# A gated recurrence: keys and last queries in one stationary, masks from ScalarE, three pairs of update banks

**Trace summary.** How to read it: one execution, slowest core, us unless ns; L and a number is a source line. 1 busy time by engine, 2 the same in 40 slices (tenths; PEclk the granted TensorE clock), 3 DMA queues, 4 the chain that set the end, 5 groups by cost and what they waited for, 6 DMA issues and landing times. The chain is left out here.

```text
span 6783.9 us, 125972 instructions
## 1 busy us (share of the span) xinstructions
PE 4882.8 (72%) x37980; PEld 2475.9 (36%) x37980; DVE 4957.0 (73%) x7563; ACT 3397.4 (50%) x6470; POOL 4044.0 (60%) x3095
## 2 busy tenths in 40 slices
PE   5777777677774989677777777777777774767777
PEld 2333333255552333233333333333333333545554
DVE  7999999788995444377777777777777773348987
ACT  4555555333332566455555555555555553423333
POOL 4555555455552222288888888888888884545554
PEclk8888888888886999899999999999999996778888
DMA  0000000000002232301111111111111113310000
GB/s 13 7 6 6 6 8 6 13 10 12 12 8 73 75 87 81 113 19 27 27 27 27 27 27 27 27 27 27 27 27 27 27 27 72 88 40 13 12 10 9
DMA packets 564044, 204.88 MB, mean 30 GB/s; under 512 B 405848, under 2 KB 533018, under 8 KB 563226
## 3 DMA queue, kind: packets, MB, share of 16 engines
q1 hardware_dynamic: 561122, 193.24, 11.9%
q10 hardware_dynamic: 2304, 4.22, 0.2%
HBM read 109.20 MB, written 91.28 MB: 30 GB/s over the span
## 5 line engine op out<-in xcount | busy, mean ns | idle before, releaser
L1493 POOL TENSOR_TENSOR rc_faded<-rc_state,rc_dc 128x512 f32<-128x512 f32 x2048 | 2242.2, 1116 | 506.6 <-ACT rc_state L1579 500.5
L1552 DVE TENSOR_TENSOR rc_arg<-rc_faded,rc_ps 128x512 f32<-128x512 f32 x2048 | 1312.5, 682 | 695.2 <-PE rc_ps L1642 693.5
L1579 ACT ACTIVATE rc_state<-rc_arg 128x512 f32<-128x512 f32 x2048 | 1256.7, 630 | 1091.4 <-DVE rc_arg L1552 1091.4
L1642 PE MATMUL rc_ps<-rc_delta,rc_kt 32*128 32x256 f32 x8192 | 738.0, 429 | 740.6 <-DVE rc_delta L1533 728.9
L294 POOL TENSOR_TENSOR ss_prod<-ss_state,ss_c_all 128x512 f32<-128x512 f32 x512 | 659.1, 1298 | 541.4 <-ACT ss_c_all L317 290.4
L1642 PEld LDWEIGHTS rc_ps<-rc_delta,rc_kt 32*128 32x128 f32 x8192 | 327.8, 184 | 1200.3 <-DVE rc_arg L1552 1157.4
L682 POOL TENSOR_TENSOR f_pv<-f_s,f_v 128x2048 f32<-128x2048 f32 x128 | 576.4, 4503 | 250.5 <-ACT f_s L721 250.3
L1626 PE MATMUL rc_ps<-rc_state,rc_kb 128*32 128x256 f32 x8192 | 631.0, 384 | 47.9 <-issue 47.9
L947 PE MATMUL f_ps<-f_qk,f_ident 128*128 128x256 f32 x2048 | 568.7, 439 | 97.5 <-DVE f_qk L827 95.0
L1605 PE MATMUL rc_ps<-rc_state,rc_qb 128*32 128x256 f32 x8208 | 626.8, 382 | 1.6 <-ACT rc_ring L1566 1.6
L391 DVE TENSOR_TENSOR_SCAN ss_state<-ss_dA,ss_ps 128x512 f32<-128x512 f32 x512 | 619.2, 1212 | 0.5
(11 more groups left out here) (247 smaller groups left out, 8210.6 us busy)
## 6 DMA issues: line engine op xcount, KB each, us to landing
sq_d<-rc_ring SPq DMA_DIRECT2D x2048, 8.0 KB
rc_vc<-v_d SPq DMA_DIRECT2D x408, 64.0 KB, 2.2
v_d<-pr_parts SPq DMA_DIRECT2D x384, 64.0 KB
po_s<-sq_d SPq DMA_DIRECT2D x128, 128.0 KB, 3.3
rc_kc<-k_d SPq DMA_DIRECT2D x34, 256.0 KB, 2.7
rc_qc<-q_d SPq DMA_DIRECT2D x34, 256.0 KB, 3.1
rc_dc<-d_d SPq DMA_DIRECT2D x34, 256.0 KB, 3.6
f_xt<-x SPq DMA_DIRECT2D x32, 256.0 KB, 2.9
```

The costliest lines, as they stand in the source:

```text
L1493: pool.tensor_tensor(pair(faded, h, p).rearrange("p c (g v) -> p c g v", v=RV), pair(state[:, (s + 1) % 2, :, :], h, p).rearrange("p c (g ...
L1552: nc.vector.tensor_tensor(pair(arg, h, p), pair(faded, h, p), ps[:, 2 * p:2 * p + 2, half(h)], ALU.add).then_inc(arg_ready, 1)
L1579: act.activation(pair(state[:, s % 2, :, :], h, p), pair(arg, h, p), ACT.Tanh).then_inc(state_ready, 1)
L1642: last = nc.tensor.matmul(ps[:, c, half(h)], kt[32 * c:32 * c + 32, grp % 2, s % GRP, :], delta[32 * c:32 * c + 32, s % 2, half(h)], start ...
```

**Starting point.**

| what | value |
|---|---|
| median of 3 runs | 6782.26 us (6779.93 to 6784.28) |
| the profiled execution's own time | 6785.63 us |
| its span in the trace | 6783.9 us |
| fades of the recurrence, first to last start | 2878.6 to 5620.1 us |
| PE (TensorE) busy | 4882.8 us, 72% |
| DVE (VectorE) busy | 4957.0 us, 73% |
| ACT (ScalarE) busy | 3397.4 us, 50% |
| POOL (GpSimd) busy | 4044.0 us, 60% |

**Reference program.**

```
def step(S, inp):                                   # S: batch, head, 32, 64
    k_t, v_t, q_t, d_t = inp
    kn = k_t / (norm(k_t) + 1e-6)
    qn = q_t / (norm(q_t) + 1e-6)
    retrieved = einsum('bhnv,bhn->bhv', S, kn)
    delta = v_t - retrieved
    S = tanh(d_t[..., None, None] * S + kn[..., None] * delta[..., None, :])
    Sq = einsum('bhnv,bhn->bhv', S, qn)
    out = Sq * (Sq * sigmoid(Sq))
    return S, out
x = x + ssm(layernorm(x))                           # 1
x = x + ffn(layernorm(x))                           # 2
x = x + recurrent(layernorm(x))                     # 3, around the step above
x = x + ffn(layernorm(x))                           # 4
```

**Patch.** The state's columns are grouped by batch within each of two head groups, so that a stationary of 32 columns holds 16 keys (negated) and 16 queries, the latter of the step before. One set of four matmuls then gives retrieval and answers; the delta tile holds both, is masked by 1 or 0, has room for two blocks of eight steps and is what the stores read, so the answer matmuls, their PSUM bank, their copies and the ring are gone. The turned keys are multiplied by a column that is 0 in the query rows while ScalarE copies them. The masked keys and queries of a chunk of 16 steps are written by ScalarE in 20 activations, one in each half turn that has no copy of turned keys; VectorE writes none. Keys are turned two steps at a time, behind the retrieval, where before it was four steps at a time between answers and update. The two halves share one bank for values and retrieval, and the second piece of the update has a pair of banks for each half. The state has one buffer in place of two. Keys and queries are loaded a chunk ahead of decays and values.

```
-GRP = 4
+GRP = 2
...
-        kb, qb = sb("rc_kb", [P, 2, BLK, P]), sb("rc_qb", [P, 2, BLK, P])
-        state = sb("rc_state", [P, 2, NC, CW])
-        delta = sb("rc_delta", [P, 2, CW])
-        ring = sb("rc_ring", [P, 2, BLK, CW])
+        kq = sb("rc_kq", [P, SR, HH * TL, 2, J, J])
+        state = sb("rc_state", [P, HH, 2, PW])
+        delta = sb("rc_delta", [P, 2, BLK, HH, XW])
...
-        RB, QB, TB = 4, 6, 7
+        RB, TB = 6, 7
+        UB = ((0, 2), (0, 4))
...
         def _(dve):
...
+            def own_part(i, s, h):
+                slot = s // BLK % 2
+                if s % BLK == 0 and h == 0:
+                    dve.wait_ge(ring_out[slot], (i * (NB // 2) + s // BLK // 2) * (G * 16) + 16)
+                dve.wait_ge(r_ps, turn(i, s, h))
+                nc.vector.tensor_tensor(delta[:, slot, s % BLK, h, :].rearrange("p (g v) -> p g v", v=RV),
+                                        ps[:, RB, 0:XW].rearrange("p (g v) -> p g v", v=RV),
+                                        bc(own[:, :].unsqueeze(2), P, J, RV), ALU.mult).then_inc(delta_ready, 1)
+            def add(i, s, h, p):
+                dve.wait_ge(up_ps, piece(i, s, h, p))
+                dve.wait_ge(faded_ready, piece(i, s, h, p))
+                nc.vector.tensor_tensor(arg[:, h, p, :].rearrange("p (b w) -> p b w", b=2),
+                                        faded[:, h, p, :].rearrange("p (b w) -> p b w", b=2),
+                                        ps[:, UB[h][p]:UB[h][p] + 2, 0:XW], ALU.add).then_inc(arg_ready, 1)
...
-                        if s % BLK in (1, 2) and h == 0:
-                            last = build(kb, nb % 2, kc, nb % 2, par, neg_head, s % BLK - 1)
...
-                        if s % BLK in (3, 4) and h == 0:
-                            last = build(qb, nb % 2, qc, nb % 2, par, one_head, s % BLK - 3)
...
+                    own_part(i, s, 0)
+                    add(i, s, 0, 0)
+                    add(i, s, 0, 1)
+                    own_part(i, s, 1)
+                    add(i, s, 1, 0)
+                    add(i, s, 1, 1)
...
         def _(act):
+            def place_heads(a, par, j, first, n):
+                src, head = ((kc, neg_head), (qc, one_head))[a]
+                at = (par * TCH + a + first) % SR
+                return act.activation(kq[:, at:at + n, :, a, :, j],
+                                      src[:, par, :, first:first + n].rearrange("p (c m) t -> p t c m", m=J), ACT.Copy,
+                                      scale=head[:, j:j + 1])
...
                 for s in range(SR):
...
-                        copy_answer(i, s, h)
...
+                            act.activation(state[:, h, p, :], arg[:, h, p, :], ACT.Tanh).then_inc(state_ready, 1)
+                        if s % GRP == 1 and h == 0:
+                            act.wait_ge(kt_ps, i * GROUPS + grp + 2)
+                            copy_turned((grp + 1) % 2)
+                        elif n < BUILDS:
...
+                            build(par, n)
+                            n += 1
...
         def _(pe):
+            def retrieve(s, h):
+                for x in range(TL):
+                    last = nc.tensor.matmul(ps[32 * x:32 * x + 32, RB, 0:XW],
+                                            kq[:, s % SR, h * TL + x, :, :, :].rearrange("p a m j -> p (a m j)"),
+                                            state[:, h, x // 2, x % 2 * XW:(x % 2 + 1) * XW], start=False, stop=True,
+                                            skip_group_check=True)
+                last.then_inc(r_ps, 1)
...
-                        answer(i, s, h)
-                        if s % GRP == 0 and h == 0:
...
-                            turn_keys(n // 2 % 2, (n % 2) * GRP)
-                        pe.wait_ge(delta_ready, turn(i, s, h))
...
+                        pe.wait_ge(delta_ready, turn(i, s, h))
+                        pe.wait_ge(arg_ready, piece(i, s, 1, 0) if h == 0 else piece(i, s, 0, 0) + PIECES)
+                        update(s, h)
+                        s2, h2 = (s, 1) if h == 0 else (s + 1, 0)
...
+                        place_values(s2, h2)
+                        pe.wait_ge(state_ready, piece(i, s2, h2, 1))
+                        retrieve(s2, h2)
+                        if s % GRP == 0:
...
+                            turn_keys(s + GRP, h)
```

More of the change, by code:

```diff
@@ L1380, in recurrence @@
     NB = SR // BLK
-    LD = 16 * (3 + PARTS * NC)
     PC = P // NC
[L1383 to L1386, removed]
+    TL = 4
+    XW = B // TL * RV
+    PW = 2 * XW
+    PIECES = HH * 2
+    GROUPS = SR // GRP
+    KQ_LD, DV_LD = 16 * 2, 16 * (1 + PARTS * NC)
     with layer_scope(nc) as ctx:
@@ L1409, in recurrence, with turn, load_kq, load_dv @@
         r_ps, delta_ready, up_ps, faded_ready, arg_ready = sem("rc_r_ps"), sem("rc_delta_ready"), sem("rc_up_ps"), sem("rc_faded_ready"), sem("rc_arg_ready")
-        q_ps, q_copied = sem("rc_q_ps"), sem("rc_q_copied")
         ring_out = [sem("rc_ring_out0"), sem("rc_ring_out1")]
         block = ctx.enter_context(nc.Block())
[L1414 to L1419, removed]
+        def turn(i, s, h):
+            return i * (SR * HH) + s * HH + h + 1
         def piece(i, s, h, p):
-            return i * (SR * NPC) + s * NPC + h * PAIRS + p + 1
-        def turn(i, s, h):
-            return i * (SR * 2) + s * 2 + h + 1
+            return i * (SR * PIECES) + s * PIECES + h * 2 + p + 1
         @block.sync
         def _(sp):
-            def load(par, chunk, t0):
-                for dst, src in ((kc, k_d), (qc, q_d), (dc, d_d)):
-                    sp.dma_start(dst[:, par, :, :].rearrange("p g t -> p (g t)"), src[chunk]).then_inc(chunk_in[par], 16)
+            def load_kq(par, chunk):
+                for dst, src in ((kc, k_d), (qc, q_d)):
+                    sp.dma_start(dst[:, par, :, :].rearrange("p g t -> p (g t)"), src[chunk]).then_inc(kq_in[par], 16)
+            def load_dv(par, chunk, t0):
+                sp.dma_start(dc[:, par, :, :].rearrange("p g t -> p (g t)"), d_d[chunk]).then_inc(dv_in[par], 16)
                 for part in range(PARTS):
@@ L1437, in load @@
                         sp.dma_start(vc[part * PC:(part + 1) * PC, par, c, :, :],
-                                     v_d[part * HH + c * HH // NC, bass.ds(t0, TCH), r0:r0 + PC].rearrange("t r v -> r t v")).then_inc(chunk_in[par], 16)
+                                     v_d[part * HH + c * HH // NC, bass.ds(t0, TCH), r0:r0 + PC].rearrange("t r v -> r t v")).then_inc(dv_in[par], 16)
             def store(slot, t0, n):
[L1441 to L1445, removed]
+                for g in range(G):
+                    x, m = g % B // TL, g % TL
+                    row = 32 * x + 16 + J * m
+                    sp.dma_start(sq_d[J * g:J * g + J, bass.ds(t0, n), :],
+                                 delta[row:row + J, slot, 0:n, g // B, m * RV:(m + 1) * RV]).then_inc(ring_out[slot], 16)
             for par in range(2):
                 sp.sem_inc(ring_out[par], 16)
-                load(par, par, par * TCH)
+                load_kq(par, par)
+                load_dv(par, par, par * TCH)
+            sp.wait_ge(kq_built, 1)
+            load_kq(0, 2)
             with sp.Fori(0, T // SR) as i:
                 for blk in range(NB):
-                    sp.wait_ge(q_copied, turn(i, (blk + 1) * BLK, 0))
+                    sp.wait_ge(delta_ready, turn(i, (blk + 1) * BLK - 1, 1))
                     store(blk % 2, i * SR + blk * BLK, BLK)
@@ L1468, in _ @@
             diagonal(pool, link, ident[:, :], 0, [[-1, P]])
-            link(pool.memset(sum_parts[:, :], 0.0))
+            link(pool.memset(sum_parts[:, :, :], 0.0))
             for part in range(PARTS):
-                diagonal(pool, link, sum_parts[:, :], -PC * part, [[-1, PC]])
+                for side in range(2):
+                    diagonal(pool, link, sum_parts[:, side, 0:PC // 2], -PC * part - PC // 2 * side, [[-1, PC // 2]])
             for m, value in ((neg_head, -1.0), (one_head, 1.0)):
@@ L1487, in _ @@
                     if s % TCH == 0:
-                        pool.wait_ge(chunk_in[par], i * LD + LD)
-                    for h in range(2):
-                        for p in range(PAIRS):
+                        pool.wait_ge(dv_in[par], i * DV_LD + DV_LD)
+                    for h in range(HH):
+                        for p in range(2):
                             pool.wait_ge(state_ready, piece(i, s, h, p))
[L1492 to L1495, removed]
+                            g0 = h * B + p * (B // 2)
+                            pool.tensor_tensor(faded[:, h, p, :].rearrange("p (g v) -> p g v", v=RV),
+                                               state[:, h, p, :].rearrange("p (g v) -> p g v", v=RV),
+                                               bc(dc[:, par, g0:g0 + B // 2, s % TCH].unsqueeze(2), P, B // 2, RV),
                                                ALU.mult).then_inc(faded_ready, 1)
@@ L1499, in _ @@
         def _(dve):
```

(180 more changed lines are left out.)

57 lines of the change are left out of this document (25 added, 32 removed).

**Forecast.** The prediction took VectorE's path in the recurrence as the bound: a half turn falls from 2.679 to about 2.51 us, and 0.169 x 1024 half turns = 173 us takes the kernel from 6782 to 6610 us, range 6560 to 6685 us.

**Effect.** Slower: a run takes 3.5% more time than it did.

| | us |
|---|---|
| before, median of 4 runs | 6781.1 (6778.09 to 6784.28) |
| after, median of 4 runs | 7018.34 (7010.05 to 7033.9) |
| ratio, 95% interval | 1.0352 (1.0333 to 1.0372): slower |
| profiled execution, span in the trace | 7033.9, 7031.9 |
| predicted | 6610 (6560 to 6685) |

A forecast was written before the change was run, and what follows sets the result against it.

The forecast's parts named there:

- builds of masked keys and queries: VectorE's writing of masked operands in the recurrence, in a quarter of the half turns; removing it was to save 0.115 us each.
- the half turn without a build: One state half's turn in the recurrence, update to next update, with no masked keys written: 2.49 us, claimed to remain the minimum.
- their removal by itself gives nothing: Separate answer matmuls on TensorE end before the delta starts, so dropping them was claimed to bring no gain.
- the strongest way to end slower: TensorE's clock falls from 0.99 to 0.50, the 0.71 us update doubles, kernel near 7315 us; slower by over 0.2%: chance 0.13.
- the sum: The recurrence's forecast total: from 2.679 to about 2.51 us a half turn, 173 us over 1024, ending at 6610 us.
- The activations on ScalarE: Small masked copies added to ScalarE, claimed to fit its idle time, as it was busy only 700 of 1200 us.
- 0.07 us: Remainder of the 2.679 us mean half turn above 2.605, estimated as key transposes ahead of an update and loop ends.

**Why the prediction was wrong.**

The prediction said that the time would fall by 173 us to 6610 us, because VectorE loses its builds of masked keys and queries from the path, and because the half turn without a build, 2.49 us, stays the floor. The kernel became 237 us slower (6781.1 to 7018.3 us).

**The main cause: TensorE's granted clock.** The step that failed is that "their removal by itself gives nothing", said of the separate answer matmuls because they end before the delta starts. They do end before it, off the path:

```profile
4001.27 0.60 PE L1605 MATMUL rc_ps<-rc_state,rc_qb 128*32 128x256 f32 x8
```

But these 0.6 us in each half turn helped to hold the clock up. From 3500 to 4700 us TensorE was granted 0.99 of 2.4 GHz before; after, the clock goes back and forth between full and half, 0.63 in the mean. At half clock VectorE waits 1.40 us for the update in place of 0.87, and a half turn takes 3.05 us in place of 2.49. Three measurements show it. With four matmuls put back as filler, result unused, the changed kernel takes 6655.5 us at a clock of 0.99. With only the answers taken out of the kernel before, that one takes 7142.0 us at 0.62, where it took 6777.3. And the time falls with the time for which a filler keeps TensorE busy: 6960 us with a filler of 0.28 us in a half turn, 6719 us with 0.39, 6658 us with 0.59.

The Trainium skill ("TensorE: Matmul & The Clock Gate", "A second HAM failure mode: psum-queue depth-cycling") says that short idle times between groups of matmuls, when they are frequent, can make the clock alternate between its two levels. The trace agrees that it alternates, with stretches at 0.50 and others up to 0.83 within 15 us; that such idle times alone are the cause is not shown, since the kernel before has them too, of 0.69 and 1.14 us, at a clock of 0.99.

The same page of the Trainium skill ("HAM oscillation — how this bites in real kernels") puts another fall down to the one long wait that a tile has for its data. At the loop ends of the kernel before the trace agrees: behind a wait of 3.37 us the update at 4085.32 us (row further down) took 1.24 us, the time of half clock, in place of 0.71. Inside the loop it does not account for the fall: no wait of TensorE there is longer than 1.14 us in the changed kernel, and the kernel before has waits as long. And with one tiny matmul a half turn that left no wait inside the loop over 0.22 us the changed kernel took 7404.7 us, at 0.50 all through.

**The fall was foreseen only as the unlikely side.** The prediction gave it as the strongest way to end slower, at 7315 us with a half turn of 3.2 us because the update of 0.71 us doubles, and gave 0.13 for slower. The mechanism is what happened; the price was too high in two ways. The half turn at half clock is 3.05 us, since VectorE's wait grows by 0.53 us and not by the whole 0.71; and the clock was low for only a part of the time, which makes a mean half turn of 2.95 us.

**What was right.** At full clock the sum nearly holds. The half turn is 2.49 us, and with VectorE's builds left out of the kernel before it takes 6667.7 us, 111 us less, where the prediction's 0.115 us a half turn gives 118. Order and shapes kept delta and sums at 0.42 and 1.28 us. The activations on ScalarE fit into its idle time: without them the changed kernel takes 6999.0 us, 0.3% less.

**What was mis-sized.** Of the mean half turn before, 0.07 us were put down to turned keys ahead of an update and to loop ends, and 0.05 of that was to go. It is the loop ends. A half turn with turned keys ahead of its update, from 3995.09 to 3997.58 us, takes 2.49 us like any other. The one over the end of a loop of 32 steps begins with an update at 4078.48 us and ends with one at 4085.32 us, 4.35 us more than 2.49. From the timeline of the kernel before:

```profile
3995.09 0.71 PE L1642 MATMUL rc_ps<-rc_delta,rc_kt 32*128 32x256 f32 x8 [0.69 <-DVE rc_delta L1533]
...
3996.82 0.66 PE L1597 MATMUL rc_ps<-rc_ident,rc_kb 128*128 128x128 f32 x4
3997.58 0.71 PE L1642 MATMUL rc_ps<-rc_delta,rc_kt 32*128 32x256 f32 x8
...
4078.48 0.71 PE L1642 MATMUL rc_ps<-rc_delta,rc_kt 32*128 32x256 f32 x8 [0.69 <-DVE rc_delta L1533]
...
4082.79 0.70 PE L1626 MATMUL rc_ps<-rc_state,rc_kb 128*32 128x256 f32 x8 [3.37 <-issue]
...
4085.32 1.24 PE L1642 MATMUL rc_ps<-rc_delta,rc_kt 32*128 32x256 f32 x8
```

The fifteen ends in that trace take 3.0 to 4.9 us more, 4.2 in the mean, and the half turn behind each, mostly begun at half clock, 0.5 us more: 71 us in all, 0.069 us a half turn. Most of it stays: in the trace of the changed kernel with filler the fifteen ends cost 50 us. So with the clock held up the changed kernel takes 6655 us and not 6610.

Not settled is what decides in detail when the clock rises and falls, and why the tiny matmul, set ahead of the turned keys, kept it at 0.50 all through. That TensorE looks busy at half clock is not enough: from 4012 to 4018 us of the changed kernel it was busy for 2.98 of each 3 us, and the clock was still at 0.50 behind that.

**What to carry to other kernels.**

Before work is taken off TensorE in a loop that waits for it in every turn, look at the granted clock there, and price the turn at half clock as a case of its own: matmuls off the path may be what holds the clock up. When the granted clock has fallen after a change, put a matmul with an unused result into TensorE's idle time; here one narrow float32 matmul a half turn turned 7018 us into 6658, 1.8% below the kernel before. Look for the fixed part of a loop (here its ends, 3.0 to 4.9 us each) in the timeline before putting a remainder down to something that the change removes.

**What the runs showed of the hardware.**

- Less work made a kernel slower: the kernel before lost 365 us (6777.3 to 7142.0 us) when matmuls off the path were left out, its clock falling from 0.99 to 0.62.
- One, two or four float32 matmuls of 32 columns in different column groups, over 256 columns of data, took the same 0.59 to 0.60 us and had the same effect on the clock (0.98 to 0.99).
- A granted clock of 0.63 in place of 0.99 made the mean half turn of the changed kernel 16% longer (2.95 us against 2.55 with filler); VectorE's own 1.7 us of work in it took the same at either clock.
- An activation of 128x256 float32 that reads and writes on-chip memory with a stride took 0.76 us; a copy of that shape from PSUM that writes contiguously took 0.37 us.
- TensorE's waits inside the loop do not tell the clock: no wait over 0.22 us at 0.50, none over 0.73 us at 0.69 (the tiny matmul ahead of the turned keys and behind them), waits up to 1.14 us at 0.99 (the kernel before).
